# Products that nobody reads, put into TensorE's queue at the ends of five kinds of stage

**Trace summary.** How to read it: one execution, slowest core, us unless ns; L and a number is a source line. 1 busy time by engine, 2 the same in 40 slices (tenths; PEclk the granted TensorE clock), 3 DMA queues, 4 the chain that set the end, 5 groups by cost and what they waited for, 6 DMA issues and landing times. The chain is left out here.

```text
span 2908.4 us, 36691 instructions
## 1 busy us (share of the span) xinstructions
PE 2280.9 (78%) x12494; PEld 1080.1 (37%) x12494; DVE 1790.6 (62%) x3175; ACT 1394.1 (48%) x2320; POOL 863.1 (30%) x854
## 2 busy tenths in 40 slices
PE   6678879999866757777766788799998668576777
PEld 2231244544355236223222222445443542352232
DVE  5958475555545725985559495655556456259865
ACT  5534626555432434645455355265554325346454
POOL 2822141000235333742037211510002343327420
PEclk8997999999978878999989989899999788789999
DMA  3002000000032131000000020000000321300000
GB/s 143 0 6 77 13 1 9 1 1 1 0 104 62 56 100 34 0 1 1 11 5 0 22 62 12 1 9 1 1 1 1 105 66 52 102 33 0 1 1 15
DMA packets 58913, 80.93 MB, mean 28 GB/s; under 512 B 10784, under 2 KB 38944, under 8 KB 58464
## 3 DMA queue, kind: packets, MB, share of 16 engines
q1 hardware_dynamic: 49376, 63.81, 6.8%
q0 software_dynamic: 4992, 10.76, 1.1%
q10 hardware_dynamic: 4352, 3.94, 0.5%
HBM read 53.83 MB, written 26.08 MB: 27 GB/s over the span
## 5 line engine op out<-in xcount | busy, mean ns | idle before, releaser
L2269 ACT ACTIVATE L1b_pr<-ps,L1b_mneg 128x512 f32<-128x512 f32 x256 | 173.8, 683 | 190.9 <-DVE L1b_mneg L2310 190.9
L2308 DVE TENSOR_REDUCE L1b_m<-ps 128x2 f32<-128x1024 f32 x128 | 156.7, 1225 | 88.7 <-PE ps L2159 82.9
L96 ACT ACT_TABLE_LOAD x44 | 56.5, 1283 | 283.0 <-PEq L495 66.2
L1520 POOL TENSOR_TENSOR L0a_db<-L0a_du,L0a_bs 128x1024 f32<-128x1024 f32 x64 | 150.5, 2360 | 105.2 <-DVE L0a_du L1631 59.6
L1520 POOL TENSOR_TENSOR L3a_db<-L3a_du,L3a_bs 128x1024 f32<-128x1024 f32 x64 | 150.5, 2360 | 104.1 <-DVE L3a_du L1631 57.6
L1943 ACT ACTIVATE L0b_pt<-ps 128x1024 f32<-128x1024 f32 x128 | 125.6, 1023 | 97.8 <-PE ps L1843 97.7
L2031 DVE TENSOR_REDUCE L0b_mx<-ps 128x1 f32<-128x512 f32 x256 | 157.8, 682 | 20.9 <-PE ps L1830 18.2
L267 POOL CAST L1g_xc<-xn 128x512 bf16<-128x512 f32 x2 | 1.5, 732 | 558.9 <-DVE xn L142 558.9
L2334 DVE COPY L1b_prt<-ps 128x512 f32<-128x512 f32 x128 | 88.5, 691 | 126.5 <-PE ps L2172 126.2
L1648 DVE TENSOR_TENSOR_SCAN L3a_hs<-ps,L3a_db 128x1024 f32<-128x1024 f32 x64 | 146.0, 2281 | 5.4 <-ACT ps L1440 5.4
L1648 DVE TENSOR_TENSOR_SCAN L0a_hs<-ps,L0a_db 128x1024 f32<-128x1024 f32 x64 | 146.0, 2281 | 4.6 <-ACT ps L1440 4.6
(11 more groups left out here) (697 smaller groups left out, 5267.4 us busy)
## 6 DMA issues: line engine op xcount, KB each, us to landing
L2f_wall<-expert_dram SPq DMA_DIRECT2D x32, 256.0 KB
L2g_wall<-expert_dram SPq DMA_DIRECT2D x32, 256.0 KB
weights<-w_dram SPq DMA_DIRECT2D x5, 941.5 KB, 13.7
L0b_qs<-stack_dram SPq DMA_DIRECT2D x32, 96.0 KB, 2.2
stack_dram<-L0b_cut SPq DMA_DIRECT2D x24, 128.0 KB, 2.1
L2b_qs<-stack_dram SPq DMA_DIRECT2D x32, 96.0 KB, 2.3
stack_dram<-L2b_cut SPq DMA_DIRECT2D x24, 128.0 KB, 2.1
L2f_xg<-slots SPq DMA_DIRECT2D x10, 288.0 KB, 4.8
```

Of the source, the lines that this page charges most:

```text
L1520: pool.tensor_tensor(db[:, n % DEEP, :, :], du[:, b, :, :], bcast(bs[:, n % DEEP, :], 1, 2), ALU.mult).then_inc(input_ready, 1)
L2269: act.activation(pr[:, s % 2, h, :], g.ps[:, 2 * (s % 2) + h, :], ACT.Exp, bias=mneg[:, s % 2, h:h + 1], accum_out=total[:, u % 2, t, h:h ...
L2308: dve.tensor_reduce(m[:, s % 2, :], g.ps[:, 2 * (s % 2):2 * (s % 2) + 2, :], AX.X, ALU.max).then_inc(max_raw, 1)
```

**Timings so far.**

| what | value |
|---|---|
| median of 3 runs | 2908.37 us (2906.75 to 2912.24) |
| the profiled execution: its time, its span | 2909.99 us, 2908.4 us |
| mean granted TensorE clock, share of full speed | 0.912 |
| PE (TensorE matmul) busy | 2280.9 us, 78% |
| DVE (VectorE) busy | 1790.6 us, 62% |
| ACT (ScalarE) busy | 1394.1 us, 48% |
| instructions | 36691 |

**Computes.**

```python
x = x + _L0_attn_b_ref(_layernorm(x), ...)   # narrow attention: 16 heads of 8, softmax over all keys
x = x + _L1_attn_a_ref(_layernorm(x), ...)   # linear attention, causal, feature map x+1 or exp(x)
x = x + _L2_ffn_ref(_layernorm(x), ...)      # experts (twice), each token takes two of eight
x = x + _L2_attn_b_ref(_layernorm(x), ...)   # narrow attention, causal
x = x + _L3_attn_b_ref(_layernorm(x), ...)   # ReLU attention by sorting and cumulative sums

def _L2_ffn_ref(x, gate_w, gate_b, w1, b1, w2, b2):
    probs = softmax(xt @ gate_w + gate_b)
    mask = (one_hot(top_k(probs, 2)).sum(axis=1) > 0)
    h1 = relu(einsum('th,ehf->etf', xt, w1) + b1)
    out_e = einsum('etf,efh->eth', h1, w2) + b2
    return einsum('eth,te->th', out_e, mask)
```

**Modification.** A helper issues n matrix products of 128x128 by 128x512 in bfloat16 from the constants `cb` into a bank of PSUM. Calls to it stand in TensorE's queue at ten places. No engine reads the bank before it is written anew, and the products wait for no semaphore and raise none.

```diff
+def idle_products(g, pe, bank, n):
+    for _ in range(n):
+        pe.matmul(g.ps[:, bank, :], g.cb[:, 0:P], g.cb[:, 0:T], start=True, stop=True)
...
 # expert_ffn, TensorE
                     results(n)
+                idle_products(g, pe, 0, 26)
                 for b in range(NB):
                     for t in range(b * KT, (b + 1) * KT):
                         at = (t - b * KT) * P
                         pe.wait_ge(summed, t // 2 + 1)
                         mm = pe.matmul(g.ps[:, 6 + b, at:at + P], both[:, t, :], g.w("ident"), start=False, stop=(t % KT == KT - 1))
                     mm.then_inc(total, 1)
+                idle_products(g, pe, 0, 3)
...
 # linear_attention, TensorE
+                idle_products(g, pe, 4, 3)
                 pe.wait_ge(out_in, NT)
                 pe.wait_ge(kv_in, NB)
                 pe.matmul(g.ps[:, 1, :], g.w("l1_wo"), o[:, 1, :], start=True, stop=True).then_inc(out_ready, 1)
+                idle_products(g, pe, 4, 4)
...
 # narrow_attention, TensorE
                     products(n)
+                idle_products(g, pe, 0, 3)
                 turn(e, 2 * NB - 1)
+                idle_products(g, pe, 0, 4)
                 turn_back(e + 1, 2 * NB - 1)
+                idle_products(g, pe, 0, 3)
                 output(e + 2, NB - 1)
+                idle_products(g, pe, 0, 4)
...
 # relu_attention, TensorE
                 finish(NB - 1)
+                idle_products(g, pe, 0, 16)
```

**Forecast.** At stage ends a chain between the engines was taken to set the time, with TensorE's products at half clock. Gains of 16 us (centring), 5 (expert sums) and 3.5 (narrow output product) made 24.5: 2884 us, between 2875 and 2897.

**Effect.** The kernel needs nearly the same time, 0.48% less.

The changed kernel takes 2895.58 us (median of 7 runs, 2893.17 to 2898.69) against 2909.11 us before (7 runs, 2905.77 to 2912.24). The ratio is 0.9952, with a 95% interval of 0.9942 to 0.9962: 14 us (11 to 17) gained, where 24.5 were forecast. The profiled execution took 2895.02 us. (The diff has nine calls, not ten.)

The account below looks back on a forecast made before the run.

Parts of the forecast that it names:

- the prediction's mechanism: At stage ends: TensorE's clock falls while it idles, so products behind run at half clock; added unread products hold it up.
- the side: Whole kernel: faster by over 0.2% with a chance of 0.88, within 0.2% 0.08, slower 0.04.
- The clock at the experts' sums: Expert stage ends: 26 products end some 3 us before the sums, clock still up; 1.2 us each at four, 5 us.
- The cost of a product: Unread products in the gaps: about 0.22 us each at full clock, so 26 take 5.7 us.
- the way to a slower kernel: Expert gaps: clock falls regardless, products cost 0.43 us, 26 overrun 8.61 us; four stages lose 2.6 us each: 2919 us; slower 0.04.
- The clock at the next centring: Stage starts behind the twelve treated ends: clock still up at the centring, gaining 16 of 20.6 us.
- The output product of the narrow attentions: Last output product in L0b, the first narrow attention: slowness costs 3.9 us, of which 3.5 us is gained.

**Why the prediction came out as it did.**

The main cause of the gain is the work that the unread products put into TensorE's array while it would stand idle: where they reach far enough into the wait, they keep the granted clock at 1.00 for the real products behind. The same products cut to 8 columns, at the same places, gave a ratio of 1.0008 (0.9998 to 1.0018) against 0.9952 with 512 columns. Behind the ReLU attention the centring and the averages ran at a mean clock of 0.57 before and at 1.00 after. By this the prediction's mechanism was right at the starts of the stages and at the narrow attentions' output products, and so was the side; it was wrong at the experts' sums, and its total was too large, 24.5 us against 14.

Which ends gave it: the linear and the ReLU attentions' products alone gave 0.9954, all that the change gives. The ReLU end alone gave 5.2 us, the linear end alone 4.7; their sum, 9.9, lies inside the interval of the two together, 9 to 18 us. Taking out the experts' products, or the narrow attentions', cost nothing that the runs could show (0.9949 and 0.9952, each within 0.002).

Point by point:

- **The clock at the experts' sums: wrong.** The prediction took 26 products to end some 3 us before the sums, held that the clock "should still be up at the sums", and counted 5 us. At the end that it had read, the products did end 2.3 us early, and the clock was 1.00 through this idleness, but it fell as the sums began (0.61, then 0.50), and they took 3.48 us instead of 3.78; over the four ends the sums became 1.2 us shorter. The step rested on one end: its gap before had a mean clock of 0.72, while the other three had 0.60 to 0.61, so the clock fell earlier there. With 34 products, which leave 0.4 to 1.3 us of idleness, the clock stayed at 1.00, the sums fell from some 396 to 288 ns each, and the four expert stages together became a further 5.2 us shorter. So in those stages the 5 us are there to be had, and the step failed by the number of products. In the whole kernel's time they didn't show: with 34 products it was 0.9951 of the time before.
- **The cost of a product: right.** It was taken at 0.22 us at full clock, and 34 of them took 7.50 us, 0.22 each (the row it was read from, four in 1.03 us, gives 0.26 by itself). So the way to a slower kernel, products that overrun the gap at twice this cost, didn't arise.
- **The clock at the next centring: right.** It was forecast to be up behind the twelve stage ends that got products, and every centring there ran at full clock: eight of these starts were slow before, none after. By the measure of the forecast (the mean over 128 products fell from 754 to 641 ns) that is 14.5 us, where 16 were counted, and 13.3 us of busy time. Not each group of products is needed for it: without the experts' products every centring behind an expert stage ran at full clock as well, as three of those four did before the change.
- **The output product of the narrow attentions: right in size, wrong as a gain of its own.** It fell by 3.5 us in the first narrow attention as counted, and by 2.0 in the causal one, which was not. Without products there, the first one's ran at full clock all the same in one profile (611 ns, both passes) and at 1053 ns in another, so its slowness before was in part only where the clock happened to fall. The causal one's was slow in all twelve passes without its products (those with 8 columns among them), between 868 and 1028 ns on the mean of a profile.
- **What the sum left out: stages that grow, and gains that make up for it.** The stages that became shorter sum to 22.1 us. In TensorE's busy time that is roughly 13.3 us of centring, 1.2 of the experts' sums, 5.5 of output products and 1.8 of the averages behind the centring. Others became 7.2 us longer, none of which was reckoned with. So the total is nearer to the forecast than its steps are, by luck: 2.0 us in the causal narrow attention and 1.8 us of averages, neither of which was counted, stand against what was missed.
- **The stage that grew most** is the linear attention, by 3.9 us in the first pass: 57.7 us at a mean clock of 0.97 before, 61.7 at 0.89 after. It was that long before the change too, in the second pass. Over all profiles it took 57.7 to 61.9 us, the longer the lower its clock. In the twelve passes of traces without any narrow attention's products (those with 8 columns among them) it took 59.1 us on the mean, in the ten with those of one or both 61.3. The narrow attentions' products may therefore lengthen it, which would take back part of what they give; but it also took 57.7 to 61.6 us without them, and 61.7 us without those of the narrow attention ahead of it, so this is a link and not a shown cause.

The Trainium skill's page TensorE: Matmul & The Clock Gate, Part 1, says that throttled is the default state of the clock and activity releases it, and that the moment of release isn't tied to the kernel's start and varies from run to run. This case agrees: products with almost no work in them did not hold the clock and full ones did, and one and the same stage ran at 0.97 in one pass and at 0.89 in the other.

What stays open: the two groups' gains don't add up (13.4 us for the linear and the ReLU ends, 8.4 for the others, 14 for all). With clock falls that move from pass to pass by up to 4 us per stage, a few runs can't part a group's own gain from where the clock then falls elsewhere. Why the clock fell at 14 expert ends with 26 products and not at two others with as long a gap is open too.

**What to carry to other kernels.**

Where TensorE waits on other engines at a stage's end and the products behind the wait run at half clock, products that nobody reads can hold the clock, but they have to be real work, and they should reach nearly to the end of the wait: with 2.1 to 3.2 us of idleness left, the products behind ran mostly at half clock at 14 of 16 ends, with 0.4 to 1.3 us at none of four. Look at the granted clock over the products that are to gain, not over the gap, and at every pass: one end's gap isn't the others'. Don't add up ends that are slow in one pass and fast in the other, as the clock that is saved there can be lost elsewhere: one such start became 1.4 us shorter in the first pass, and the linear attention behind it 3.9 us longer. An end that is slow in every pass is safer, but no proof: of two such ends, the stage behind the ReLU attention gave 5.2 us by itself, while the causal narrow attention's faster output product didn't show in the kernel's time. Only the whole kernel's time over several runs tells.

**What the runs showed of the hardware.**

- At an expert end the clock fell not in the idle stretch but after it: 1.00 over 2.3 us without a product, then 0.61 and 0.50 over the 3.6 us in which TensorE was busy again. It needn't be so: with 3.16 us of idleness the mean over the gap was 0.92, so it fell within it, and after two gaps of 2.09 and 2.20 us it didn't fall at all.
- It came back quickly at the first of these ends: 0.89 in the microsecond after, 1.00 in the next two.
- An unread product of 512 columns in bfloat16 costs 0.22 us at full clock when queued (34 in 7.50 us), so by this estimate a gap of 8 us takes some 36 of them. 34 of them delayed nothing at that end: the sums waited for VectorE's additions all the same (0.87 and 0.22 us).
